# Issuing the score matmuls of an attention two heads at a time instead of one

### Which function is being tuned?

```python
q_c = jnp.einsum('bthl,ld->bhtd', q_lat, Wq_up_c)
q_e = jnp.einsum('bthl,ld->bhtd', q_lat, Wq_up_e)
...
q = jnp.concatenate([q_c, _apply_rope(q_e, cos, sin)], axis=-1)
k = jnp.concatenate([k_c, _apply_rope(k_e, cos, sin)], axis=-1)
scale = 1.0 / math.sqrt(DH)
scores = jnp.einsum('bhqd,bhkd->bhqk', q, k) * scale
causal = jnp.tril(jnp.ones((t, t), dtype=bool))
scores = jnp.where(causal[None, None], scores, -jnp.inf)
att = jax.nn.softmax(scores, axis=-1)
y = jnp.einsum('bhqk,bhkd->bhqd', att, v)
y = y.transpose(0, 2, 1, 3).reshape(b, t, c)
return y @ Wc
```

### Which lines change?

The S step covered one head; now it covers two, a first and a second half of the unit. The two matmuls of a step follow each other on TensorE, and so do their exponentials on ScalarE. The second half stands where the third head stood (0.48 against 0.24 x 2), so heads 1 and 3 are each moved ahead of what stood between them and the head before. The value matmuls still come right behind the fourth head's, and the causal mask on GpSimd still behind its exponential. Banks, waits and shapes stay.

```diff
                     for kt in range(4 * g + 4):
                         at = s_at(before[g] + 4 * min(kt, 4 * g) + sum((4, 3, 2, 1)[:max(kt - 4 * g, 0)]))
-                        for hd in range(4):
-                            add(at + 0.24 * hd * min(4, 4 * g + 4 - kt), "S", g, kt, hd)
+                        add(at, "S", g, kt, 0)
+                        add(at + 0.48 * min(4, 4 * g + 4 - kt), "S", g, kt, 1)
                         if kt >= 4 * g:
-                            add(at + 0.73 * min(4, 4 * g + 4 - kt), "CAUSAL", g, kt)
+                            add(at + 0.49 * min(4, 4 * g + 4 - kt), "CAUSAL", g, kt)
...
-                elif step[1:6] == (QUADS - 1, "S", GROUPS - 1, 0, 2):
+                elif step[1:6] == (QUADS - 1, "S", GROUPS - 1, 0, 1):
...
             elif kind == "S":
-                g, kt, hd = args
+                g, kt, half = args
...
-                i = 4 * u + hd
-                keys, queries = kT_s[:, kt * P:(kt + 1) * P], qT_b[g % 2][hd]
-                apart = 4 if quad == QUADS - 1 and i >= LAST_S + 3 else 2
-                pe.wait_ge(exp0_done, SS * quad + (i - apart if i > 2 else 0) + CREDIT)
-                nc.tensor.matmul(ps[:, a0_s_bank(quad, i), jd * P:], keys, queries[:, jd * P:], start=True, stop=True).then_inc(s0_ps, 1)
-                if hd == 3 and kt % 2 and kt > 1:
+                for hd in (2 * half, 2 * half + 1):
+                    i = 4 * u + hd
+                    keys, queries = kT_s[:, kt * P:(kt + 1) * P], qT_b[g % 2][hd]
+                    apart = 4 if quad == QUADS - 1 and i >= LAST_S + 3 else 2
+                    pe.wait_ge(exp0_done, SS * quad + (i - apart if i > 2 else 0) + CREDIT)
+                    nc.tensor.matmul(ps[:, a0_s_bank(quad, i), jd * P:], keys, queries[:, jd * P:], start=True, stop=True).then_inc(s0_ps, 1)
+                if half and kt % 2 and kt > 1:
                     a0_pe_values(pe, quad, g, kt - 3)
                     a0_pe_values(pe, quad, g, kt - 2)
-                elif hd == 3 and kt == 1 and g:
+                elif half and kt == 1 and g:
...
             elif kind == "S":
-                g, kt, hd = args
+                g, kt, half = args
                 jd, u = a0_jd(g, kt), a0_unit(g, kt)
                 wait(act, pv_ps, 40 * quad + u - 3 + RING)
...
-                i = 4 * u + hd
-                act.wait_ge(s0_ps, SS * quad + i + 1)
-                nc.scalar.activation(slots(quad, u, hd, hd + 1)[:, 0, jd * P:], ps[:, a0_s_bank(quad, i), jd * P:], ACT.Exp, scale=SCALE0).then_inc(exp0_done, 1)
-                if kt == 1 and g and hd == 3:
+                for hd in (2 * half, 2 * half + 1):
+                    i = 4 * u + hd
+                    act.wait_ge(s0_ps, SS * quad + i + 1)
+                    nc.scalar.activation(slots(quad, u, hd, hd + 1)[:, 0, jd * P:], ps[:, a0_s_bank(quad, i), jd * P:], ACT.Exp, scale=SCALE0).then_inc(exp0_done, 1)
+                if kt == 1 and g and half:
                     a0_act_values(act, quad, g - 1)
```

More of the change, by code:

```diff
@@ L1305, in a0_pe_step @@
             elif kind == "S":
-                g, kt, hd = args
+                g, kt, half = args
                 jd, u = a0_jd(g, kt), a0_unit(g, kt)
-                if kt == 0 and hd == 0:
+                if kt == 0 and half == 0:
                     if quad == 0 and g == 0:
@@ L1311, in a0_pe_step @@
                     pe.wait_ge(bm_done, 8 * quad + 2 * g + 2)
-                if kt == 4 * g and hd == 0:
+                if kt == 4 * g and half == 0:
                     pe.wait_ge(kts_done, 4 * quad + g + 1)
-                i = 4 * u + hd
-                keys, queries = kT_s[:, kt * P:(kt + 1) * P], qT_b[g % 2][hd]
-                apart = 4 if quad == QUADS - 1 and i >= LAST_S + 3 else 2
-                pe.wait_ge(exp0_done, SS * quad + (i - apart if i > 2 else 0) + CREDIT)
-                nc.tensor.matmul(ps[:, a0_s_bank(quad, i), jd * P:], keys, queries[:, jd * P:], start=True, stop=True).then_inc(s0_ps, 1)
-                if hd == 3 and kt % 2 and kt > 1:
+                for hd in (2 * half, 2 * half + 1):
[5 more added lines that the diff above has]
+                if half and kt % 2 and kt > 1:
                     a0_pe_values(pe, quad, g, kt - 3)
                     a0_pe_values(pe, quad, g, kt - 2)
-                elif hd == 3 and kt == 1 and g:
+                elif half and kt == 1 and g:
                     a0_pe_values(pe, quad, g - 1, 4 * g - 2)
@@ L1397, in a0_act_step @@
             elif kind == "S":
-                g, kt, hd = args
+                g, kt, half = args
                 jd, u = a0_jd(g, kt), a0_unit(g, kt)
                 wait(act, pv_ps, 40 * quad + u - 3 + RING)
-                if "F0a" in layers and quad == 0 and u == 2 and hd == 0:
+                if "F0a" in layers and quad == 0 and u == 2 and half == 0:
                     act.wait_ge(w0_saved, 16)
-                i = 4 * u + hd
-                act.wait_ge(s0_ps, SS * quad + i + 1)
-                nc.scalar.activation(slots(quad, u, hd, hd + 1)[:, 0, jd * P:], ps[:, a0_s_bank(quad, i), jd * P:], ACT.Exp, scale=SCALE0).then_inc(exp0_done, 1)
-                if kt == 1 and g and hd == 3:
+                for hd in (2 * half, 2 * half + 1):
[3 more added lines that the diff above has]
+                if kt == 1 and g and half:
                     a0_act_values(act, quad, g - 1)
```

### Where does the old version spend its time?

The page is one execution under the profiler, slowest core; times in us unless marked ns, Lnnn a source line. Parts: engine busy times, 40 slices in busy tenths (PEclk is TensorE's granted clock), DMA queues, the critical chain, the costliest instruction groups (busy, mean ns, idle before and its releaser), DMA issues.

```text
span 1502.9 us, 21688 instructions
## 1 busy us (share of the span) xinstructions
PE 1391.0 (93%) x7180; PEld 1016.9 (68%) x7180; DVE 1097.4 (73%) x2583; ACT 942.2 (63%) x1635; POOL 417.7 (28%) x536
## 2 busy tenths in 40 slices
PE   4899997799999999999989999889997799888997
PEld 3678885555656565655558887668775688866776
DVE  5567787788877877877337668877788677766775
ACT  3678883256777777767768888655553455435554
POOL 8100001542252251330100002845551000034554
PEclk9999999799999999999999999999999899999999
DMA  6311110000000000000023111112331000022332
GB/s 189 111 43 44 40 45 1 1 1 2 1 1 1 2 1 1 1 2 1 1 85 142 43 56 44 72 57 114 112 134 35 23 22 15 9 83 84 109 113 84
DMA packets 24238, 72.27 MB, mean 48 GB/s; under 512 B 2624, under 2 KB 13120, under 8 KB 19584
## 3 DMA queue, kind: packets, MB, share of 16 engines
q1 hardware_dynamic: 23408, 70.86, 13.5%
q10 hardware_dynamic: 720, 0.04, 0.0%
HBM read 67.35 MB, written 3.54 MB: 47 GB/s over the span
## 4 chain that ended last, share of the span: by engine, by line
PE 65%; DVE 20%; ACT 7%; issue 6%; POOL 1%; DMA 0%; DVEq 0%; ACTq 0%; POOLq 0%; SPq 0%
PE ps L506 12%; PE ps L508 11%; PE ps L507 11%; PE ps L1298 9%; PE ps L1318 9%; PE ps L1268 8%; DVE hs L1012 4%; ACT hs_hi L954 3%; DVE mx L1431 2%; DVE hs_lo L985 2%; DVE ps L1428 1%; PE ps L1715 1%; DVE h_lo L804 1%; DVE xn L482 1%; DVE nt L417 1%
## 5 line engine op out<-in xcount | busy, mean ns | idle before, releaser
L1431 DVE TENSOR_REDUCE mx<-ps 128x1 f32<-128x384 f32 (+2 forms) x384 | 218.0, 600 | 49.5 <-PE ps L1298 48.6
L1298 PE MATMUL ps<-kT_m,qT_m 128*128 128x512 f32 (+3 forms) x640 | 240.4, 406 | 12.0 <-POOL qT_m L1503 4.5
L793 ACT ACTIVATE h<-ps,b1T 128x512 f32<-128x512 f32 x256 | 166.9, 681 | 77.7 <-PE ps L508 61.7
L1405 ACT ACTIVATE prob<-ps 128x512 f32<-128x512 f32 (+1 forms) x320 | 161.2, 593 | 75.5 <-PE ps L1318 74.5
L804 DVE TENSOR_TENSOR h_lo<-h,h_hi 128x1024 fp32r<-128x1024 f32 x128 | 159.8, 1249 | 60.4 <-ACT h_hi L798 60.4
L1298 PEld LDWEIGHTS ps<-kT_m,qT_m 128*128 128x128 f32 x640 | 120.6, 194 | 97.2 <-DVE mx L1431 40.7
L1428 DVE CUSTOM_DVE_ANT_0 ps<-ps,maskw 128x512 f32<-128x512 f32 (+3 forms) x256 | 155.7, 623 | 35.5 <-PE ps L1298 35.1
L1405 ACT ACTIVATE probx<-ps 128x512 f32<-128x512 f32 (+2 forms) x320 | 138.3, 502 | 53.8 <-PE ps L1318 52.0
L985 DVE TENSOR_TENSOR hs_lo<-hs,hs_hi 128x512 fp32r<-128x512 f32 x136 | 113.6, 835 | 76.2 <-ACT hs_hi L954 75.3
L954 ACT ACTIVATE hs_hi<-hs 128x512 fp32r<-128x512 f32 x136 | 85.9, 631 | 124.4 <-DVE hs L1012 124.4
L907 POOL TENSOR_TENSOR sgw<-sg,cwb1a 128x512 f32<-128x512 f32 x64 | 85.4, 1336 | 276.5 <-ACT sg L971 270.5
(11 more groups left out here) (235 smaller groups left out, 3045.9 us busy)
## 6 DMA issues: line engine op xcount, KB each, us to landing
cwb<-cwd SPq DMA_DIRECT2D x32, 512.0 KB, 3.6
cwb1a<-cwd SPq DMA_DIRECT2D x16, 1024.0 KB, 4.7
cwb1b<-cwd SPq DMA_DIRECT2D x16, 1024.0 KB, 4.7
wraw<-in_W SPq DMA_DIRECT2D x16, 256.0 KB, 3.2
m1raw<-in_m SPq DMA_DIRECT2D x1, 3264.0 KB, 13.2
w0d<-W SPq DMA_DIRECT2D x1, 2048.0 KB, 8.5
W<-w0d SPq DMA_DIRECT2D x1, 2048.0 KB, 9.5
tabq<-in_rope SPq DMA_DIRECT2D x8, 256.0 KB, 3.0
```

The source lines that it names most:

```text
L793: nc.scalar.activation(h[:, c, :], ps[:, c, :], ACT.Gelu, bias=b1T[:, e * CH + c:e * CH + c + 1]).then_inc(h_done, 1)
L1298: nc.tensor.matmul(o, qT_m[:, g % 2, hd, t * P:(t + 1) * P], kT_m[:, k0:k1], start=True, stop=True).then_inc(mx_ps, 1)
L1405: nc.scalar.activation(slots(quad, u, hd, hd + 1)[:, 0, jd * P:], ps[:, a0_s_bank(quad, i), jd * P:], ACT.Exp, scale=SCALE0).then_inc(exp0 ...
L1431: nc.vector.tensor_reduce(out=mx0[:, g % 2, t, hd, c:c + 1], in_=ps[:, bank, 0:w], axis=AX.X, op=ALU.max).then_inc(mx_done, 1)
```

### What were the times without the change?

| | |
|---|---|
| median of three runs | 1505.07 us (1502.71 to 1507.93) |
| time of the profiled execution | 1505.07 us |
| its span | 1502.9 us |
| PE busy | 1391.0 us (93%), 7180 instructions |
| DVE busy | 1097.4 us (73%), 2583 instructions |
| ACT busy | 942.2 us (63%), 1635 instructions |
| POOL busy | 417.7 us (28%), 536 instructions |
| 640 to 680 us of the span (inside A0) | PE 39.77, DVE 31.39, ACT 28.48, POOL 14.33 us busy, granted clock 1.00 |

### Faster or slower?

| | before | after |
|---|---|---|
| median | 1506.13 us (1502.71 to 1508.65, 6 runs) | 1516.68 us (1511.81 to 1520.85, 6 runs) |
| profiled execution, its span | 1505.07, 1502.9 us | 1512.85, 1510.7 us |
| PE, DVE, ACT busy | 93%, 73%, 63% | 92%, 72%, 62% |

The account below looks back on a forecast made before the run. It took TensorE, VectorE and ScalarE as all nearly full, none saturated, with readers running dry at bursts. Some 38 bursts x 0.20 = 7.6 us, taken as 7 us, made it slower by about 0.5%: 1512 us, range 1494 to 1524.

Parts of the forecast that it names:

- the order around the burst of value matmuls: Attention stage: VectorE's last MX one S earlier before each burst, ScalarE's first S one MX later behind; 7 us slower, chance 0.47.
- nearly full: Attention stage: TensorE, VectorE and ScalarE all nearly full, none saturated; one S and MX take 0.40 us, readers 0.60 and 0.59.
- the extra gap per burst: At each value-matmul burst, each reader's shift is half of the 0.40 us of an S and an MX: 0.20 us.
- the number of bursts that pay: Attention stage: some 38 of 80 bursts counted at 0.20 us, 7.6 us, taken as 7; 16 us the most.
- the units on the diagonal: Attention stage: the 64 diagonal units of 160 are narrow and have slack, so they were left out of the loss.
- The way to a faster end: MX weight loads: a tenth of 97.2 us idle comes back through earlier-filled banks, about 1495 us; chance of faster 0.33.

### Why the prediction came true, and where its sum was off

The prediction forecast a loss of 7 us, 1512 us; measured were 1516.68 us against 1506.13, 10.5 us, inside its range of 1494 to 1524.

- **The main cause is the order around the burst of value matmuls, as it said.** The prediction's mechanism was that pairing two score matmuls (S, read by ScalarE) leaves both readers one matmul longer without work at each burst of value matmuls, which feeds neither VectorE nor ScalarE. At most bursts TensorE used to run S, MX, S, burst, MX, S and now runs MX, S, S, burst, MX, MX, S (MX is a maximum matmul, read by VectorE). VectorE gets its last maximum matmul earlier before the burst, ScalarE its first score matmul later behind it, and both run dry for longer. Pairing only the two heads next to the burst cost 10.4 us, all of the loss; pairing only the other two cost 3.2 us. Moving the burst one MX later gave back some 6 us. VectorE's idle time ahead of its reductions was 85.0 us before, 95.2 us after, 95.7 us with the pair at the burst alone and 86.0 us with the other pair alone.
- **The cost goes through the readers, not through TensorE's order.** With the exponentials and the reductions of three of the four groups of heads (quads) both halved, the paired order lost 0.79 us a quad instead of 3.07, though the distance from MX to MX over a burst still grew from 2.42 to 2.67 us and the one from S to S from 2.46 to 2.75 us. Halving one reader's load alone helped little or not at all: 3.37 us with short exponentials, 2.64 us with short reductions. So one busy reader is enough to hold the loss, though the prediction's "nearly full" says too much: over 640 to 680 us of the kernel before, VectorE was busy 31.39 and ScalarE 28.48 of 40 us. The Trainium skill, Perfetto Trace Analysis, section Optimization Strategy, says that the same gap repeating on the engine that should be saturated can mean too little SBUF or PSUM for the next tile. The trace agrees as far as the gap goes, though the gap is one of the readers: it comes again at the bursts, 1.94 us on VectorE and 2.08 us on ScalarE at one of them, with four and three banks to bridge it. That more banks would close it was not tried.
- **The step that was mis-sized is the extra gap per burst and the number of bursts that pay.** It took the gap as half of the 0.40 us of an S and an MX, 0.20 us, let 38 of 80 bursts pay it, 7.6 us, and put the units on the diagonal at nothing because they were narrow and had slack (a unit is one key tile of one query group with its four heads; those on the causal diagonal have fewer columns). The distance over a burst grew by 0.28 us both from MX to MX (2.42 to 2.70) and from S to S (2.46 to 2.74), medians over the bursts with both kinds of work; a quad of 20 bursts lost 3.07 us, 0.15 us each, so on average about half of the longer gap reaches the end. By the starts of each unit's first S the diagonal units, put at nothing, lost 0.9 and 0.8 us in quads 1 and 2, 1.9 us in all four quads, and the other 24 of a quad's 40 units 2.0 and 2.2 us, 7.7 us in all. That the latter meets the sum's 7.6 us is partly luck: they hold 48 bursts, so it is 0.16 us at each of them and not 0.20 us at 38, and what a pair away from the burst costs is in it. The slack was there in part: in quad 1 the four units of the first query group, all diagonal, lost nothing (8.92 us before, 8.78 after).
- **A second cost was not in it.** With three banks for S, the second S of a pair waits for an exponential. Idle time of the weight loads for S that an exponential ended was 24.7 us before and 39.3 us after. With only the first two heads paired, away from the burst, the kernel lost 3.2 us (interval 1 to 5), and ScalarE's idle time rose from 129.3 to 134.0 us while VectorE's stayed (86.0 us). This cost doesn't add to the other: a quad lost 1.3 us with the pair away from the burst, 3.3 us with the pair at the burst and 3.07 us with both. With the burst moved one MX later, which took VectorE's idle time back to 86.0 us but left ScalarE's gap at 2.76 us and the pairs, the kernel lost 4.8 us; how that divides between ScalarE's gap and the waits of the pairs stays open.
- **The way to a faster end didn't come.** It was said that two MX in a row might fill VectorE's banks earlier and free MX from waiting behind an S, and that a tenth of the idle time of the weight loads for MX would come back. That idle time was 97.2 us before and 99.3 us after. The part of it that VectorE's reductions ended did fall, from 40.7 + 29.3 = 70.0 to 37.5 + 25.3 = 62.8 us, but the rest of it grew by more.

### What carries over to other kernels?

In this kernel the order around 80 bursts was worth some 10 us. Where one engine feeds two readers through few buffers and now and then turns to long work that feeds neither, look at the order right before and right behind that work: each reader's last job should be issued as late as possible before it and its first as early as possible behind. Batching two jobs for one reader lengthened both readers' gaps here, by 0.28 us at a burst. To find what such a gap costs, relieve all readers at once: here one that was still busy kept the loss at 2.64 to 3.37 us a quad, and with both relieved 0.79 us was left.

### What did the runs show that was not expected?

In the kernel before, halving ScalarE's exponentials in three of the four quads gave 11 us (ratio 0.9928, 0.9904 to 0.9952), halving VectorE's reductions there 7 us (0.9956, 0.9940 to 0.9972), both together 23 us (0.9850, 0.9830 to 0.9871). The intervals leave open whether ScalarE's part is the larger one and whether both together are more than the sum; the quads say so: 2.83, 1.97 and 5.88 us shorter than 116.50 us. VectorE's share of busy time in the stage was the higher one (31.39 against 28.48 us of 40), and its reductions lost more busy time by the halving (218.0 to 159.9 and 155.7 to 113.4 us in its two groups, against 161.2 to 125.7 and 138.3 to 107.4 us of exponentials), and yet ScalarE's load was worth more by the quads. The Trainium skill, Perfetto Trace Analysis, section Identifying the Most-Contended Engine, calls the engine with the highest occupancy the one to work on first; between these two readers the measurement decided for the other one.

TensorE's busy share says little here: it went from 93% to 92% while the readers starved 10 us longer. In the kernel before an MX recorded as 0.39 us long at 501.73 us was followed by an S at 501.96 us, so the recorded durations overlap by 0.16 us, and a wait of up to that length need not show as idle time in the row:

```profile
501.73 0.39 PE L1298 MATMUL ps<-kT_m,qT_m 128*128 128x512 f32 x1
...
501.96 0.40 PE L1318 MATMUL ps<-qT_b,xT_hi 128*128 128x512 f32 x1
```
